# A decoder of two layers on one core: weight preparation moved into an attention's drain, load queues split, ScalarE's copies and issues reordered

## The edit

- Setup: the small loads are split over the SyncE and ScalarE queues, with the mask row first on ScalarE's; VectorE works on the mask row when that row is there.
- `set_tables` (clearing and filling `vals`, or `counter` and `spread`) is called ahead of the steps on GpSimd instead of in step 2. This is so in all three narrow attentions.
- The DMA of the turned maxima (mT to qs) is issued by ScalarE behind its own copy, not by SyncE between its other transfers.
- In cross0 ScalarE copies the first turned output (onT) ahead of part 5's exponential, not behind it.
- In the gelu projection the copy of the prepared W_exp comes after the gelus.
- `weights_phase` is gone: W_up and W_down are made in step 16 of cross0, and the six halves of the rotary projections in steps 17 to 22, one each, through the single bank `lateb`, which TensorE, ScalarE and VectorE pass on in turn. The removed function is shown above and left out here.

```diff
-        small.append((maskrow[:, 0, :], a["mask_Bx1x1xS2_ff0"].rearrange("b o t k -> b (o t k)")))
...
-            for dst, src in small:
+            for dst, src in small[0::2]:
                 sp.dma_start(dst, src).then_inc(small_loaded, 16)
...
-            sp.wait_ge(small_loaded, 16 * len(small))
             sp.wait_ge(mask_chain, 6)
             sp.dma_start(a["mask_scratch"].rearrange("c b k -> b c k"), maskpart[:]).then_inc(mask_stored, 16)
             sp.wait_ge(mask_stored, 16)
+
+        @block.scalar
+        def _(act):
+            act.dma_start(maskrow[:, 0, :], a["mask_Bx1x1xS2_ff0"].rearrange("b o t k -> b (o t k)")).then_inc(row_loaded, 16)
+            for dst, src in small[1::2]:
+                act.dma_start(dst, src).then_inc(small_loaded, 16)
...
-            dve.wait_ge(small_loaded, 16 * len(small))
-
+            dve.wait_ge(row_loaded, 16)
...
+            dve.wait_ge(small_loaded, 16 * len(small))
...
-            con_loaded, late_loaded = sem("con_loaded"), sem("late_loaded")
+            con_loaded, late_loaded = sem("con_loaded"), several("late_loaded", len(LATE))
+            lateb = bank("lateb")
+            down_turned, up_high, less_done, highs, lows = (sem("down_turned"), sem("up_high"), sem("less_done"),
+                                                            sem("highs"), sem("lows"))
+
+            late_part = lambda t: (LATE[(t - NP - 1) // 2], (t - NP - 1) % 2) if 0 <= t - NP - 1 < 2 * len(LATE) else None
+            of_part = lambda name, low, half: v[name][:, low, 4 * half:4 * half + 4, :].rearrange("p j e -> p (j e)")
+            late_scale = {"wqT": HD1 ** -0.5, "wkT": 1.0, "wvT": 1.0}
...
-            def max_rows(n, b):
-                sp.wait_ge(front_emptied, filled(f"max{b}", n))
-                sp.dma_start(qs[MAXROW:MAXROW + 3, n % LANES, :, b * S:(b + 1) * S], mT[:, n % 2, b, :]).then_inc(
-                    m_rows[b][n % 2], 16)
...
-                if has(t - 4):
-                    max_rows(t - 4, 1)
-                if has(n):
...
-                if has(t - 3):
-                    max_rows(t - 3, 0)
...
+                            sp.dma_start(whole_weights(v, i), a[name]).then_inc(late_loaded[i], 16)
...
+            set_tables()
...
-                        if t == 2:
-                            set_tables()
...
                 act.copy(mT[:, n % 2, b, :], frontb[0:3 * H, 0:S]).then_inc(front_emptied, 1)
+                act.wait_ge(front_emptied, filled(f"max{b}", n))
+                act.dma_start(qs[MAXROW:MAXROW + 3, n % LANES, :, b * S:(b + 1) * S], mT[:, n % 2, b, :]).then_inc(
+                    m_rows[b][n % 2], 16)
...
+                    if u == 5 and masked and has(t - 5):
+                        copy_onT(t - 5, 0)
                     if has(e):
                         i = 8 * e + j
                         act.wait_ge(b_ready, i + 1)
...
-                    if u == 5 and masked and has(t - 5):
-                        copy_onT(t - 5, 0)
+                    if u == 5 and masked and t == NP:
+                        act.wait_ge(stage_chain["up"], STAGE * 9)
+                        act.copy(v["W_up"][:, 0, :], v["up_odd"][:]).then_inc(up_high, 1)
+                        act.wait_ge(down_turned, 1)
+                        act.copy(v["W_down"][:].rearrange("p j d -> p (j d)"), lateb[:]).then_inc(highs, 1)
+                    if u == 5 and masked and late_part(t):
+                        name, half = late_part(t)
+                        act.wait_ge(less_done, t - NP)
+                        act.activation(of_part(name, 0, half), lateb[:], ACT.Copy, scale=late_scale[name]).then_inc(highs, 1)
...
+                    if u == 7 and masked and t == NP:
+                        dve.wait_ge(up_high, 1)
+                        dve.tensor_tensor(v["W_up"][:, 1, :], v["up_odd"][:], v["W_up"][:, 0, :].bitcast(F32), ALU.subtract)
+                    if u == 7 and masked and late_part(t):
+                        name, half = late_part(t)
+                        dve.wait_ge(highs, t - NP + 1)
+                        dve.scalar_tensor_tensor(of_part(name, 1, half), lateb[:], late_scale[name],
+                                                 of_part(name, 0, half).bitcast(F32), ALU.mult, ALU.subtract).then_inc(lows, 1)
...
+                    if u == 3 and masked and t == NP:
+                        pe.wait_ge(stage_chain["down"], STAGE * 9)
+                        for j in range(NJ):
+                            mm = pe.transpose(lateb[:, j * P:(j + 1) * P], v["down_odd"][:, j * P:(j + 1) * P], ident[:])
+                        mm.then_inc(down_turned, 1)
+                    if u == 3 and masked and late_part(t):
+                        name, half = late_part(t)
+                        i, at = LATE.index(name), slice(half * 512, (half + 1) * 512)
+                        pe.wait_ge(late_loaded[i], 16 * 3)
+                        pe.wait_ge(highs, 1)
+                        if t > NP + 1:
+                            pe.wait_ge(lows, t - NP - 1)
+                        pe.matmul(lateb[:], v["less_last"][:], whole_weights(v, i)[:, at], start=True, stop=False)
+                        pe.matmul(lateb[:], v["last_row"][:], bias_half(v, i, half), start=False, stop=True).then_inc(less_done, 1)
...
-            act.wait_ge(exp_ready, 1)
-            act.copy(v["L0_ffn_W_exp"][:], expb[:])
...
             run_steps(act, step, 0)
+            act.wait_ge(exp_ready, 1)
+            act.copy(v["L0_ffn_W_exp"][:], expb[:])
...
-            weights_phase(nc, a, v)
```

More of the change, by code:

```diff
@@ L151, in setup_phase @@
                                                             sem("masks_zero"), sem("masks_ready"))
-        last_zero = sem("last_zero")
+        last_zero, row_loaded = sem("last_zero"), sem("row_loaded")
         stat_ready, mask_chain, mask_stored = sem("stat_ready"), sem("mask_chain"), sem("mask_stored")
@@ L454, in _ @@
                         for i, name in enumerate(LATE):
-                            sp.dma_start(whole_weights(v, i), a[name]).then_inc(late_loaded, 16)
+                            sp.dma_start(whole_weights(v, i), a[name]).then_inc(late_loaded[i], 16)
                             for half in range(2):
                                 sp.dma_start(bias_half(v, i, half), a["L1_attn_b" + name[1]][:, half * 512:(half + 1) * 512]
-                                             ).then_inc(late_loaded, 16)
-            if masked:
-                sp.wait_ge(late_loaded, 16 * 3 * len(LATE))
+                                             ).then_inc(late_loaded[i], 16)
         @block.gpsimd
@@ L1018, in butterfly_operation @@
     eng.tensor_tensor(product, old, weight, ALU.mult).then_inc(chain, 1)
[L1021 to L1060, removed]
```

## The computation

```python
x = x + L0_attn(ln(x))                 # causal, 16 heads, q = x itself, v 512 wide, gelu, Wf
x = x + L0_xattn(ln(x), ctx, mask)     # 16 heads of 8, additive mask, wq wk wv wo
x = x + L0_ffn(ln(x))                  # butterfly weights, 9 stages up and 9 down
x = x + L1_attn(ln(x))                 # 16 heads of 64, rotary, causal, softmax, wo
x = x + L1_xattn(ln(x), ctx, mask)     # 16 heads of 8, biases
x = x + L1_ffn(ln(x))                  # shared experts + 8 routed experts, top 2
# in L1_attn:
q = (x @ wq.T + bq); k = (x @ wk.T + bk); v = (x @ wv.T + bv)
q, k = rope(q, k)
```

## Baseline

| | |
|---|---|
| time, median of 3 | 1671.48 us (1668.6 to 1671.78) |
| profiled execution | 1670.64 us, span 1668.8 us |
| PE busy / VectorE / ScalarE / GpSimd | 83% / 68% / 48% / 45% of the span |
| setup (no PE work) | 0 to 28 us |
| self, gelu projection, cross0, weights phase | up to about 302, 349, 641 and 666 us |

### One profiled run, no edit

One profiled execution on the slowest core, in us unless ns is written; L12 is line 12 of the kernel. 1 busy time (PEld: TensorE's weight loads), 2 busy tenths in 40 slices (PEclk: granted clock), 3 DMA queues, 4 the chain that ended last, 5 costly groups with the idle time before them and its releaser, 6 DMA issues. The chain is left out here.

```text
span 1668.8 us, 44228 instructions
## 1 busy us (share of the span) xinstructions
PE 1389.1 (83%) x15744; PEld 1100.1 (66%) x15744; DVE 1134.3 (68%) x4096; ACT 801.5 (48%) x1968; POOL 743.3 (45%) x1085
## 2 busy tenths in 40 slices
PE   0599898847999987977999999999873788866998
PEld 0367666635666663865777777778752566655998
DVE  4576776377888752656878788787626676755777
ACT  1355555534555542433555565555542566643332
POOL 2877774035344310215666666666516544321000
PEclk9999999867999996888999999999975999967999
DMA  4333321035555420010000000000003454300000
GB/s 116 109 88 98 94 83 47 2 120 154 161 153 150 135 74 1 1 38 1 2 2 2 1 2 2 2 2 2 2 1 92 113 143 138 98 1 4 17 16 16
DMA packets 79768, 95.17 MB, mean 57 GB/s; under 512 B 11281, under 2 KB 70993, under 8 KB 74200
## 3 DMA queue, kind: packets, MB, share of 16 engines
q1 hardware_dynamic: 79576, 92.65, 19.3%
HBM read 70.10 MB, written 21.00 MB: 55 GB/s over the span
## 5 line engine op out<-in xcount | busy, mean ns | idle before, releaser
L1244 POOL TENSOR_TENSOR rot_qk<-rot_turns 128x512 f32<-128x512 f32 x128 | 163.8, 1280 | 162.5 <-DVE rot_turns L1365 159.4
L599 ACT ACTIVATE cross_expT<-cross_scoreB 128x512 f32<-128x512 f32 x256 | 152.0, 598 | 128.8 <-PE cross_scoreB L774 126.6
L713 DVE CUSTOM_DVE_ANT_0 self_seen<-self_scoreA,v_causal 128x128 bf16<-128x128 f32 x512 | 113.6, 282 | 74.8 <-PE self_scoreA L774 74.8
L1282 ACT COPY rot_pT<-rot_turn 128x512 f32<-128x512 f32 x128 | 82.1, 642 | 164.7 <-PE rot_out L1443 159.5
L1235 POOL TENSOR_TENSOR rot_probs<-rot_probs,rot_inv 128x512 f32<-128x512 f32 x128 | 133.0, 1041 | 24.4 <-DVE rot_inv L1328 22.2
L713 DVE CUSTOM_DVE_ANT_0 cross_seen<-cross_scoreA,cross_mask_q 128x128 bf16<-128x128 f32 x512 | 117.6, 287 | 38.5 <-PE cross_scoreA L774 38.4
L1262 ACT ACTIVATE rot_probs<-rot_score,rot_negmax 128x128 f32<-128x128 f32 x512 | 142.6, 437 | 0.0
L706 DVE TENSOR_REDUCE cross_negmax<-cross_scoreA 128x4 f32<-128x512 f32 x128 | 87.7, 689 | 62.1 <-PE cross_scoreA L774 59.9
L774 PE MATMUL cross_scoreA<-cross_ks,cross_qs 125*128 125x128 bf16 x1024 | 104.4, 227 | 28.8 <-DMA cross_ks<-mask_scratch 17.5
L1365 DVE TENSOR_TENSOR rot_turns<-rot_proj,v_rope_cos 128x512 f32<-128x512 f32 x128 | 87.8, 686 | 56.6 <-PE rot_proj L976 56.6
L506 POOL TENSOR_SCALAR_AFFINE_SELECT self_expT<-self_expT 128x512 f32<-128x512 f32 x128 | 80.5, 635 | 63.3 <-ACT self_expT L599 63.0
(11 more groups left out here) (306 smaller groups left out, 4059.8 us busy)
## 6 DMA issues: line engine op xcount, KB each, us to landing
stack_scratch<-cross_part SPq DMA_DIRECT2D x32, 384.0 KB, 5.0
cross_qs<-stack_scratch SPq DMA_DIRECT2D x64, 192.0 KB
cross_ks<-stack_scratch SPq DMA_DIRECT2D x64, 192.0 KB
stack_scratch<-self_part SPq DMA_DIRECT2D x16, 384.0 KB
self_qs<-stack_scratch SPq DMA_DIRECT2D x32, 192.0 KB
self_ks<-stack_scratch SPq DMA_DIRECT2D x32, 192.0 KB
v_w_up<-in_L_ffn_up_weights SPq DMA_DIRECT2D x9, 512.0 KB, 4.0
v_w_down<-in_L_ffn_down_weights SPq DMA_DIRECT2D x9, 512.0 KB, 4.9
```

The lines of the kernel that those rows point to most:

```text
L599: act.activation(expT[:, j % 4, :], scoreB[j % 2][:], ACT.Exp).then_inc(exp_done, 1)
L713: dve.tensor_tensor_reduce(seen[:, (8 * k + u) % 3, i, :], scoreA[u % 2][:, i * S:(i + 1) * S], hidden, -1.0, 3e38, ALU.add, ALU.min, to[: ...
L1244: pool.tensor_tensor(qk[:, n % 2, u % 2, u // 2], turns[:, i % 2, 0], turns[:, i % 2, 1, ::-1, :], ALU.add).then_inc(rotated, 1)
L1282: act.copy(pT[:, un % 2, :], turnb[:]).then_inc(pT_ready, 1)
```

## A guess before measuring

Most of what moves was taken to stand on the path, since other engines had nothing else at the joints. Terms 7 + 3.5 + 8 + 11 + 5 = 34.5 us, rounded down to 32 for overlaps, gave 1639.5 us, range 1624 to 1656.

## Measured

The kernel now needs 1.5% less time.

The changed kernel took 1645.62 us (median of 4, 1644.47 to 1650.84) against 1671.63 us before: a ratio of 0.9851, 95% interval 0.9833 to 0.9869, or 26.0 us less. The profiled execution took 1650.84 us, 5.2 us above the median, so its lengths of stages, which add up to 19.7 us less than before and not to 26.0, carry a few us that the typical execution doesn't have.

What follows compares the result with a forecast made beforehand.

Steps and rivals of the forecast that it cites:

- Setup, forecast 7 us: Setup: VectorE idled 10.22 us for the last small load; two queues end the issues sooner, gaining 7 us.
- Gelu projection, forecast 3.5 us: Gelu projection: TensorE waited 3.68 us for first gelus behind the copy of W_exp; moving the copy gains 3.5 us.
- Clears ahead, forecast 8 us: Narrow attentions: earlier clears shorten each cross-attention's fill by about 3 us, self's by 1 or 2; 8 us in all.
- Weights in the drain, forecast 11 us: End of cross0: 25.2 us joint becomes about 7.5 us, halves in steps 17 to 20 cost perhaps 6; net gain 11.
- Copy of onT ahead of the exponential, forecast 5 us: Cross0: 16 TensorE waits made 14.9 us; copying onT ahead of part 5's exponential gains 5 us.
- half of it, less what the exponential loses: Cross0, copy of onT: half of the 14.9 us of waits, less the exponential's loss, gives 5 us.
- Issues on ScalarE, forecast nothing net: Narrow attentions: each issue held SyncE 0.78 us; on ScalarE exponentials come a little later, rows a little sooner; nothing net.
- The way to the other side that had been named: Narrow attentions: 96 issues reach TensorE through late exponentials, 0.5 us each; 48 us outweigh gains, 1688 us; slower given 0.05.

Runs made afterwards that it cites:

- a third run: Changed kernel with ScalarE's first copy of onT behind part 5's exponential again: 1662.24 us, ratio 0.9938 to the kernel before.

## Afterwards

### Why the prediction was right on the total and wrong in three of its terms

**The outcome.** The change gained 26.0 us (1671.63 to 1645.62 us), and 1639.5 us, with 1624 to 1656 us, had been forecast. The gain comes from idle time of TensorE in and behind cross0, the stage that fell from 316.2 to 292.3 us. Two parts make it: with the copy of onT (the first turned output, for which TensorE waits) put back behind the exponential the changed kernel took 1662.24 us (16.6 us more), and with the weight preparation put back as a phase of its own 1656.22 us (10.6 us more). Setup gave 5.9 us and the gelu projection about 3.6 us by the traces; no run put these back alone. Against them stands one loss of 10.9 us: with the DMA issues of the turned maxima back on SyncE the kernel took 1634.75 us. These parts happen to add up to 25.8 us, which proves little: the single figures are uncertain by several us, and the clears, which put back alone made 1653.34 us (7.7 us more), are left out of the sum.

**Setup, forecast 7 us: right, a little large.** The step was that VectorE's wait of 10.22 us for the last small load shortens with two load queues. The first root (the square root that opens a phase's layer norm) came at 24.00 instead of 29.85 us, 5.85 us sooner. The wait went away; the statistics of x, which ended 4.5 us later beside the second queue's loads, then set the end.

**Gelu projection, forecast 3.5 us: right.** TensorE's wait of 3.68 us for the first gelus, which stood behind ScalarE's copy of W_exp, is gone.

**Clears ahead, forecast 8 us: not borne out.** The step was that ScalarE's wait for the cleared tile, which lasted until 382.95 us in cross0, sets the fill of each attention. Step 3 of cross0's fill did fall, from 17.3 to 13.9 us with the issues on SyncE, but step 4 then took 14.4 instead of 12.6 us, so half was given back. Cross1's step 3 took 19.6 us with and without. And the memset now runs beside the first operation of the phase: VectorE's 0.18 us became 2.65 us in cross0 and 3.51 us in cross1, which held the root by 1.45 and 2.30 us. With the issues on SyncE the kernel took 1634.75 us with the clears ahead and 1633.59 us with them in step 2: worth nothing that this measures. In the changed kernel itself, with the issues on ScalarE, putting the clears back into step 2 made 1653.34 us, but with two executions near 1649 and two near 1658 us; the profiled one of 1649.0 us doesn't show a loss, and what the other two lost stays open. There the clears in step 2 also made the first rows of maxima be issued behind a large transfer, and TensorE waited 4.51 instead of 2.22 us for them.

**Weights in the drain, forecast 11 us: right, in its terms too.** Putting the phase back cost 10.6 us. From the end of the last statistics to the next layer norm 24.9 us became 8.9 us (7.5 forecast), and the halves of the matrices made in steps 17 to 20 cost 6.5 us (6 forecast): 71.0 us from the last cast of queries and keys to the last statistics, 64.5 us without them. Part of it is the clock: by itself the phase ran at a granted clock of 0.57 (before) or 0.50 (in the changed kernel with the phase kept), and a half took 4.1 us at the lower level; in the drain it took 2.2 us at full speed.

**Copy of onT ahead of the exponential, forecast 5 us: right mechanism, far too small.** The step that was mis-sized is "half of it, less what the exponential loses": half of the 14.9 us that TensorE waited for this copy. With nothing else changed the waits fell from 14.5 to 2.6 us, nearly all of them, and the stage by 13.6 us, the time by 16.6 us; alone in the kernel before they fell from 14.9 to 5.8 us and the time by 10.3 us (1669.68 to 1659.37 us, undisturbed steps of 15.18 to 14.7 us). No loss for the exponential, which comes 0.26 us later, shows. Over half of what the stage gained less when the copy went ahead alone (7.8 against 13.6 us) is the weights phase behind it, which took 3.1 us longer at a granted clock of 0.50 instead of 0.57. That phase is gone from the changed kernel. The attention itself gained 10.9 and 13.6 us.

**Issues on ScalarE, forecast nothing net: wrong.** The step was that ScalarE "idles half the time" and so only delays exponentials a little, while the rows arrive sooner. A share of busy time doesn't tell where in a step the slack is. In cross1 the chain of mT copy, issue, exponential, oS copy is what TensorE's next product waits for: the exponential began 1.11 instead of 0.14 us after the mT copy, and TensorE's waits for oS over eleven steps went from 4.3 to 20.8 us, and back to 5.1 us with SyncE issuing. Cross1 took 233.5 us against 224.4 us before and 224.0 us with SyncE; self's steps 15.13 against 14.95 us. The rows didn't arrive sooner where it mattered: TensorE's wait for them in cross1 was 3.4 us against 1.2 us. Something was gained too, and less than lost: cross0 was 2.4 us shorter with ScalarE issuing. The way to the other side that had been named, late exponentials at 0.5 us for each of 96 issues, is this mechanism, at 10.9 instead of 48 us.

The total came out near by luck: the two misses that cost time (clears up to 8, issues 10.9) met one that gave it (the copy, 11.6 us above its term).

### What to carry to other kernels

A small copy that TensorE waits for belongs ahead of a long operation on the same engine: each step of this loop became about 0.5 us shorter (15.18 to 14.7 us) for a reordering of two instructions. A DMA issue held the engine that issued it for its whole length (0.73 us here; the exponential began 0.1 us after its end), so it belongs on an engine whose next instruction nobody waits for, however idle the other one looks. Small products moved out of a phase of their own behind a barrier and in among others also ran at the full clock here, a half in 2.2 instead of 4.1 us. Clears moved into the idle start of a phase can still hold VectorE there; look at what starts in the same microsecond.

### What the runs showed of the hardware that was not expected

- A VectorE operation on 32 elements per partition took 3.51 us instead of 0.18 us while GpSimd's memset of 4096 elements ran (3.52 us), and 2.65 us beside one of 3072 elements (2.66 us).
- A transfer of 12 KB on ScalarE's queue, issued at 59.14 us, 1.4 us behind SyncE's stack transfers of the same tiles, let TensorE's product start only at 66.53 us; issued 0.19 us ahead of them at 57.88 us the product started at 62.41 us, and issued 0.6 us ahead at 57.52 us, in a third run, at 60.11 us. The small transfer on its own queue did not get past the large ones.
- Loads of x beside a second queue's small loads: the statistics that follow them ended at 19.0 us instead of 14.5 us, though the last issue came 5.0 us sooner. That they would share the DMA engines was expected, the 4.5 us were not.
